# Distances stored on two queues, first table load alone, and matmuls of 512 zero columns after each wave of a time-warping table

## The edit

SyncE stores the forward half of the second part of the distances as soon as the forward square root is done (`d_fwd`), and ScalarE's queue stores the backward half. Before, SyncE issued both, one after the other, after both square roots. The second and third load are issued only once the first has landed; before, all three were issued together. TensorE gets, at the end of its work of waves 5 to 23, one bf16 matmul of 512 columns of zeros (128 rows, 64 columns of weights, into partitions 64 to 127 of bank 2, which nobody reads), and four of them at the end of its work of wave 4.

```diff
@@ SyncE
             sp.wait_ge(dpre, 16 * RW)
-            for h, (a, z) in enumerate(((0, P), (P, SL))):
-                sp.wait_ge(d_ok, h + 1)
-                sp.dma_start(skewed(ds, 0, KR, a, z - a), DS[0:KR, a:z]).then_inc(dst[h], 16)
-                sp.dma_start(skewed(ds, 1, KR, a, z - a), DS[B0:B0 + KR, a:z]).then_inc(dst[h], 16)
+            sp.wait_ge(d_ok, 1)
+            sp.dma_start(skewed(ds, 0, KR, 0, P), DS[0:KR, 0:P]).then_inc(dst[0], 16)
+            sp.dma_start(skewed(ds, 1, KR, 0, P), DS[B0:B0 + KR, 0:P]).then_inc(dst[0], 16)
+            sp.wait_ge(d_fwd, 1)
+            sp.dma_start(skewed(ds, 0, KR, P, SL - P), DS[0:KR, P:SL]).then_inc(dst[1], 16)
+            for h in range(2):
                 sp.wait_ge(dst[h], 32)
             for w in range(len(CUTS) - 1):
                 c = slice(CUTS[w] * CB, CUTS[w + 1] * CB)
+                if w == 1:
+                    sp.wait_ge(dld[0], 16)
                 sp.dma_start(DP[:, :, c], ds[:, :, CB + c.start:CB + c.stop]).then_inc(dld[w], 16)
@@ ScalarE
-                nc.scalar.activation(fwd, DPS[0:HP, c].rearrange("p (a t) -> p a t", a=2), ACT.Sqrt)
+                ins = nc.scalar.activation(fwd, DPS[0:HP, c].rearrange("p (a t) -> p a t", a=2), ACT.Sqrt)
+                if h == 1:
+                    ins.then_inc(d_fwd, 1)
                 nc.scalar.activation(bwd, DPS[HP:P, c].rearrange("p (a t) -> p a t", a=2), ACT.Sqrt).then_inc(d_ok, 1)
+            act.wait_ge(dpre, 16 * RW)
+            act.wait_ge(d_ok, 2)
+            act.dma_start(skewed(ds, 1, KR, P, SL - P), DS[B0:B0 + KR, P:SL]).then_inc(dst[1], 16)
@@ TensorE, for w in range(NS)
                 if w >= 4:
                     ways_T(w - 4)
+                for _ in range(4 if w + 1 == FIRST else 1 if FIRST <= w < NS - 3 else 0):
+                    mm(PS[HP:P, 2, :], idle[:, 0:HP], idle[:, :], skip_group_check=True)
```

More of the change, by code:

```diff
@@ L255, in build @@
             "yn_ok", "yT_ps", "xth_ok", "xtl_ok", "wf_ok", "g_ps", "u_ps", "silu_ok", "h_ok", "dn_ps", "x2_ok"))
-        (zn_ok, zT_ps, zT_sb, zsq_ok, cn_ok, aa_ok, d_ps, d_pos, d_ok, big_ok, dpre, xo_ok, fed_ok) = map(sem, (
-            "zn_ok", "zT_ps", "zT_sb", "zsq_ok", "cn_ok", "aa_ok", "d_ps", "d_pos", "d_ok", "big_ok", "dpre", "xo_ok", "fed_ok"))
+        (zn_ok, zT_ps, zT_sb, zsq_ok, cn_ok, aa_ok, d_ps, d_pos, d_fwd, d_ok, big_ok, dpre, xo_ok, fed_ok) = map(sem, (
+            "zn_ok", "zT_ps", "zT_sb", "zsq_ok", "cn_ok", "aa_ok", "d_ps", "d_pos", "d_fwd", "d_ok", "big_ok", "dpre", "xo_ok", "fed_ok"))
         q3_sb = [sem(f"q3_sb{t}") for t in range(Q)]
```

## The computation

```python
x = x + attention(layernorm(x), ctx)            # 16 heads, 77 keys
x = x + ffn(layernorm(x))                       # int weights, SiLU gate
x = x + align(ctx, layernorm(x))                # below, per batch
x = x + moe(layernorm(x))                       # 8 experts, top 2

def align(small, large):                        # 77 x 128, 512 x 128
    D = sqrt(maximum(|small|^2 + |large|^2 - 2 small @ large.T, 0))
    # R[i,j] = D[i,j] + min(R[i-1,j], R[i,j-1], R[i-1,j-1])
    R = dtw_cost(D)
    i_idx, j_idx, valid = backtrack(R)          # from (76, 511) to (0, 0)
    return zeros(512, 128).at[j_idx].add(small[i_idx] * valid)
```

## The kernel as it stood

| | us |
|---|---|
| time, median of 3 runs | 182.41 (181.56 to 183.22) |
| the profiled execution: its own time | 182.43 |
| its span on core 0, the slowest | 180.7 (the other cores 177.7 to 180.1) |
| TensorE busy | 140.3 |
| VectorE busy | 103.7 |
| ScalarE busy | 46.5 |

### Its profile

One profiled execution on the slowest core, in us unless ns is written; L12 is line 12 of the kernel. 1 busy time (PEld: TensorE's weight loads), 2 busy tenths in 40 slices (PEclk: granted clock), 3 DMA queues, 4 the chain that ended last, 5 costly groups with the idle time before them and its releaser, 6 DMA issues.

```text
span 180.7 us, 2963 instructions; the slowest of 8 cores (177.7 to 180.7 us)
## 1 busy us (share of the span) xinstructions
PE 140.3 (78%) x1056; PEld 107.8 (60%) x1056; DVE 103.7 (57%) x420; ACT 46.5 (26%) x110; POOL 51.5 (28%) x117
## 2 busy tenths in 40 slices
PE   6887978978548788956999999999433337899993
PEld 2555846878548474834665788886321214389992
DVE  1487876402225736748898988642444444487553
ACT  3124452353502064221112222223300000132220
POOL 7599879999930402000000000000600000200000
PEclk9997899999957999995555555555555555799998
DMA  5759992000000000042000000000000000000000
GB/s 57 145 159 187 274 340 84 0 0 4 0 0 0 0 0 10 30 120 46 2 0 0 4 0 4 2 0 0 4 0 0 0 0 0 0 2 4 0 0 29
DMA packets 2556, 6.78 MB, mean 38 GB/s; under 512 B 512, under 2 KB 1774, under 8 KB 2286
## 3 DMA queue, kind: packets, MB, share of 16 engines
q1 hardware_dynamic: 2396, 6.34, 13.6%
q10 hardware_dynamic: 146, 0.27, 0.6%
HBM read 5.39 MB, written 1.21 MB: 37 GB/s over the span
## 4 chain that ended last, share of the span: by engine, by line
PE 43%; POOL 22%; DVE 17%; DMA 7%; issue 6%; ACT 2%; POOLq 0%; SPq 0%; ACTq 0%; DVEq 0%
PE PS L1035 41%; DVE hit L932 6%; POOL W13L L452 6%; DMA AW<-in_attn_dram 3%; POOL WS L433 3%; DVE WS L901 3%; POOL W13H L451 3%; DMA PT<-cost_skewed 2%; DVE MM L896 2%; DMA cost_skewed<-PT 1%; POOL JR L391 1%; POOL JR L390 1%; POOL WS L389 1%; POOL W13L L382 1%; DVE XN L685 1%
## 5 line engine op out<-in xcount | busy, mean ns | idle before, releaser
L1035 PE MATMUL PS<-idle 128*128 128x512 bf16 (+1 forms) x54 | 21.1, 487 | 3.6 <-POOL idle L344 1.5
L1035 PE MATMUL PS<-WS,ident 64*64 64x128 f32 (+1 forms) x112 | 18.8, 401 | 3.6 <-DVE WS L901 2.9
L1035 PE MATMUL PS<-hs,blk 128*128 128x1 f16 x39 | 7.2, 185 | 14.1 <-DVE hit L932 14.1
L473 POOL TENSOR_SCALAR XO<-X,AW 128x128 f32<-128x128 f32 x2 | 1.2, 611 | 56.8 <-DVE FX L882 56.8
L932 DVE SCALAR_TENSOR_TENSOR hit<-JH,PS,FT 128x16 f32<-128x16 f32 x39 | 9.9, 255 | 11.9 <-PE PS L1035 11.9
L901 DVE TENSOR_TENSOR_SCAN WS<-MM,WS,PT 64x64 f32<-64x64 f32 x44 | 15.1, 343 | 1.5
L1035 PEld LDWEIGHTS PS<-hs,blk 128*128 128x128 f16 x39 | 4.0, 103 | 17.3 <-DVE hit L932 17.3
L896 DVE TENSOR_TENSOR MM<-WS 64x64 f32<-64x64 f32 x54 | 11.4, 212 | 4.7 <-DMA PT<-cost_skewed 2.5
L1035 PEld LDWEIGHTS PS<-WS,ident 64*64 64x64 f32 x112 | 11.3, 204 | 4.6 <-DVE WS L901 4.4
L1035 PE MATMUL PS<-VX,PT 128*128 128x144 f32 x80 | 12.5, 303 | 1.1 <-ACT PT L560 1.1
L637 ACT ACTIVATE US<-PS,tiny 128x128 f16<-128x128 f32 (+1 forms) x14 | 5.1, 363 | 32.0 <-PE PS L1035 32.0
(11 more groups left out here) (266 smaller groups left out, 337.3 us busy)
## 6 DMA issues: line engine op xcount, KB each, us to landing
MW<-in_moe_dram SPq DMA_DIRECT2D x1, 2048.0 KB, 13.1
MW<-in_moe_dram SPq DMA_DIRECT2D x1, 1028.0 KB, 15.3
cost_skewed<-W13L SPq DMA_DIRECT2D x2, 448.0 KB, 4.9
wi<-in_ffn_dram SPq DMA_DIRECT2D x1, 576.0 KB, 8.4
PT<-cost_skewed SPq DMA_DIRECT2D x1, 416.0 KB, 5.1
AW<-in_attn_dram ACTq DMA_DIRECT2D x1, 258.0 KB, 5.9
X<-in_x_dram SPq DMA_DIRECT2D x2, 128.0 KB, 4.2
CX<-in_ctx_dram SPq DMA_DIRECT2D x1, 243.5 KB, 5.8
```

The lines of the kernel that those rows point to most:

```text
L1035: return nc.tensor.matmul(o, l, r, start=start, stop=stop, **kw)
```

## Timing with the edit

Change in run time: +2.3%.

The changed kernel takes 186.56 us (186.06 to 187.17, 4 runs) against 182.81 us for the kernel before beside it (181.56 to 183.52): ratio 1.023, 95% interval 1.016 to 1.030. It is slower by 4.2 us (0.023 x 182.81). Its profiled execution took 186.31 us, its slowest core, core 1, spans 184.6 us; the other cores span 182.1 to 184.5 us.

The account below looks back on a forecast made before the run. Bounds: the store-load round trip before wave 5 and TensorE at clock 0.50. Gains of 2.2 (round trip) + 3.1 (last nine waves) + 1.7 (behind wave 26) = 7.0 us gave 175.6 us, range 173.0 to 180.0.

Parts of the forecast that it names:

- The round trip: Second stores to loads before wave 5: earlier backward store gains 0.7 us, first load alone 1.5, 2.2 of VectorE's 2.52 us wait.
- that the clock would stay at 1.00: TensorE from wave 5: with a wait of some 0.3 us filled by four matmuls and more columns per wave, clock stays 1.00.
- the idle gap before wave 5: VectorE's 2.52 us wait for the first load until 81.71, in which TensorE's granted clock falls from 1.00 to 0.50.
- The price of the clock: Gain from a kept clock: some 3.1 us at the end of wave 26, and 1.7 in the sum behind it.
- The 3.1 us: Gain by the end of wave 26: last nine waves return from 4.59 to 3.28 us a pair.
- The way to the other side: Clock falls anyway on some core; 19 matmuls at 0.42 us cost 8 us less slack and round trip: about 187 us; 0.09.
- a slack of 0.2 us in 4: TensorE at 0.50 in the early waves: busy 3.8 of 4 us, so 0.2 to spare for added matmuls.

## Review

### Why the prediction was wrong

**Main cause.** The kernel became slower because the 19 matmuls of 512 zero columns behind waves 5 to 23 run on a TensorE at a granted clock of 0.50 (1.2 GHz), where it already was the engine in the chain or within 0.2 us in 4 of being it. All 23 added matmuls by themselves, put into the kernel before, took the time from 182.64 to 188.00 us (ratio 1.027); the new stores and loads by themselves took it to 181.17 us (0.992); with the nineteen left out and everything else kept it was 181.38 us. From VectorE's first instruction of wave 5 to the walk back, all eight cores of the kernel before took 46.4 us and those of the changed kernel 51.2 to 53.3 us.

**The round trip, forecast at 2.2 us: right in its mechanism, too large in its size.** The prediction had the earlier stores bring 0.7 us and the first load alone 1.5 us. From the end of the last square root to the issue of the loads it was 3.1 us on core 0 before and 2.5 us on core 6 with the stores and loads changed alone, and the first load landed 4.2 us after its issue before and 2.5 us then. VectorE's wait for it went from 2.52 us to 0.22. But the 2.52 us were the longest wait of eight cores, in one execution, taken for that of the chip: the cores waited 1.67 us in the mean before and 0.13 us then, and the kernel gained 1.5 us (interval 0.5 to 2.4).

**The step that failed: that the clock would stay at 1.00.** The prediction took the idle gap before wave 5 for what lost the clock, and so a gap closed and filled for a clock kept. The gap was closed, and the clock fell anyway. In the changed kernel the clock fell on one core at 84 us, after three further waves at full clock, with TensorE busy 1.44 of the 2 us before and no wait over 0.6 us. On another it fell between 78 and 80 us with TensorE busy 1.70 of 2 us before. The Trainium skill, page "TensorE: Matmul & The Clock Gate", section "Part 1: The HAM clock gate", says that the gate follows how busy the array has been of late. The traces agree in so far as what was added moved the fall. The same page, section "HAM oscillation — how this bites in real kernels", gives the rule to leave TensorE no long idle gaps. Here the clock fell without one, so that rule was not enough to keep it; with it as the only condition the time would have been the forecast 175.6 us, and 186.56 us was measured.

**What holds the clock is how much TensorE is given, and from when.** One matmul per wave begun at wave 1 carried all eight cores to 84 us at 1.00, and all were at 0.50 soon after 88 us (185.21 us). Two per wave begun at wave 5 held 1.00 to 100 us or longer on the four cores that got there at full clock, and did nothing but cost on the four that did not: spans of 172.7 to 178.1 us beside 190.2 to 191.6 us in one execution, 193.99 us for the kernel. Two per wave from wave 1 held it to 113 us or longer on seven cores of eight. That the nineteen would lift the clock back once it was gone is refuted too: with TensorE busy 4.00 of 4 us at 0.50 it stayed there to the end of the walk back.

**The price of the clock was about right, and better than its working.** The prediction gave a kept clock 3.1 us up to the end of the waves and 1.7 us between them and the walk back, 4.8 us. With two matmuls per wave from wave 1, a core that kept the clock took 40.8 us from wave 5 to the walk back in place of 46.4: 3.2 us less up to the last scan of wave 26, and 2.4 us less behind it. The slowest of the seven that kept it took 42.5 us, 3.9 us less. The 3.1 us do not follow from what was said for them: nine waves that each save half of 4.59 - 3.28 us would be 5.9 us. The one execution in which no core lost the clock early took 176.78 us, inside the forecast range. But the metric is the slowest core, and in three executions of four one core lost it and the time was 183 us.

**The way to the other side came out near in its number, in part by luck, and was weighed badly.** "The clock falls anyway, each added matmul takes 0.42 us, less the slack and the round trip" gave 187 us; 186.56 was measured. The price of one matmul was right: two late waves took 5.48 us for 4.59, which is two times 0.45 us. The early pairs took 3.70 us for 3.28, so they swallowed 0.4 of the 0.9 us of two matmuls, where the prediction had a slack of 0.2 us in 4. So the matmuls by themselves cost 4.9 us and not the 8 us less about 1; that and a round trip worth 1.5 us and not 2.2 worked against each other. This way got a chance of 0.09. The trace of before had two warnings. From 84 us on TensorE was busy 3.80 of 4 us at 0.50 and the clock did not rise, so the waves' own work did not bring the clock back, and nothing in the rows said that one matmul more per wave would keep it. And the clock did not need the gap to fall. This is core 6 of the kernel before, a window (length, TensorE busy, count, granted clock, DMA share, GB/s) and TensorE's last matmuls of wave 4:

```profile
78.60:78.70 0.10, 0.10 (x3) 0.71 0.73 276
```

```profile
78.47 0.24 PE L1035 MATMUL PS<-SEL,FX 128*64 128x20 f16 x3
```

The granted clock (0.71 in that tenth of a microsecond, 1.00 before it and 0.50 behind it) fell while TensorE was busy; its gap began at 78.71.

**Open.** Why, at two matmuls per wave, one core in eight loses the clock and another does not, with the same program, was not tried further. Nor was a placement of the added matmuls inside TensorE's waits for ScalarE's signs, or a number that would hold all cores.

### What to carry to other kernels

Added matmuls that are to hold TensorE's clock are a bet with two prices, and both can be read beforehand: what a kept clock returns, and what each matmul costs at 1.2 GHz if the clock is lost, on an engine that may be in the chain. On eight cores the slowest decides, so a bet that seven cores win is lost: look at the granted clock of every core through the whole stage. And before closing a gap for the clock's sake, see whether the work on either side of the gap has ever held the clock by itself.

### What the runs showed of the hardware

TensorE's granted clock fell from 1.00 to 0.50 in the middle of steady work, with TensorE busy 1.44 us of 2 and no idle time over 0.6 us, and did not rise again in 38 us of work at 4.00 us busy of 4. Cores of one execution with the same program fell at times some 7 us apart (in the changed kernel core 4 between 76 and 78 us, core 1 at 84 us).

A third level showed in the expert stage: 0.81. In the changed kernel's trace cores 0 to 3 were at 0.81 from 168 us to the end, and cores 4 to 7 at 1.00 until their matmuls ended. This is core 1, then core 5:

```profile
168.00:172.00 4.00, 4.00 (x32) 0.81 0.00 0
```

```profile
168.00:172.00 4.00, 4.00 (x38) 1.00 0.02 4
```

(Windows of TensorE alone: length, busy, count, granted clock, DMA share, GB/s.) From the first step of the walk to the end, core 1 took 55.4 us (184.6 - 129.24) and core 5 52.6 us (184.1 - 131.46). With the stores and loads changed alone cores 0, 1, 6 and 7 were at 0.81 from 164 us on and the other four at 1.00; with the four matmuls behind wave 4 kept as well it was cores 2 and 3, and with one matmul per wave from wave 1 cores 4 and 5. So in all four traces that show the level it took both cores of a batch or neither. The Trainium skill, "TensorE: Matmul & The Clock Gate", section "Part 1: The HAM clock gate", states a limiter at 13/16 that takes a whole die once three of its cores run dense matmuls. The level agrees with it, and so do cores 0 to 3 of the changed kernel; cores 4 to 7, which ran the same matmuls, do not, nor do the pairs of the other three traces, and there the measurement decides. Whether the changed kernel meets this level more often than the one before was not tried.
